# A graph network's edge counts: from a stage of their own into the edge loop

## What was changed

Counts inside the edge loop, eight items a step, an f32 first layer.

There are now 208 groups of eight items, one in each step of the edge loop. Their products go to two PSUM banks (6 and 7), of up to five windows each; so the edge weights have one bank in place of two, and the hidden layer one in place of two. The first layer is one f32 product in place of three bf16 ones, and the attributes are loaded once in place of three times. ScalarE loses `pack_attrs` and gains two copies out of the banks in each step; VectorE loses `attr_rest` and gains the one-hot rows (`hots_lo`, `hots_key`) and the carry; four buffers of nine windows take the place of two of 32, and their stores stand on the SyncE queue between the loads of attributes, four steps behind. `KEEP`, a number of products that nobody reads, is 0.

```diff
-SLOTS = P // WIN
+PER_BANK = BANK // VW
+SLOTS = 9
 GI = SLOTS - 1
-NGR = -(-(NCH + NWIN - 1) // GI)
+NGR = NG
+NSTG = 4
+KEEP = 0
...
-        WQ = 6 * BANK
+        WQ = 5 * BANK
+        CNT = 6 * BANK
...
-                    pack_attrs(1 - j % 2)
+            def counts_out(j):
+                act.wait_ge(items_in, 1)
...
+                act.wait_ge(stage_free, 1)
...
+                n = PER_BANK * VW
+                a.copy(stage_c[:, j, 0:n], ps[:, CNT:CNT + n]).then_inc(bank_free[0], 1)
+                a.copy(stage_c[:, j, n:GCOLS], ps[:, CNT + BANK:CNT + BANK + GCOLS - n]).then_inc(chain_o, 1)
...
+            def hots(dst, n, e, g, buf):
+                shape = [P, GI, n // 2, 2]
+                return v.tensor_tensor(pairs(dst[:, buf, :, :]), pairs(iota_b[:, 0:n].unsqueeze(1)).to_broadcast(shape),
+                                       e[:, ds(g * GI, GI), :].unsqueeze(2).to_broadcast(shape), ALU.is_equal)
...
+            def carry_on(at, j):
+                dve.wait_ge(cnt_out, 1)
...
+                v.tensor_tensor(first, first, stage_c[:, (j - 1) % NSTG, ds(at, VW)], ALU.add).then_inc(chain_c, 1)
...
-                b = WQ + (j % 2) * BANK
+                b = WQ
+                at = load_carry(gi - 1) if carry else None
...
-                if make is not None and attrs_too:
-                    attr_rest(j % 2, 1, A_AT[1])
+                if more:
+                    hots_lo(gi + 1, j + 1)
...
-                if make is not None and attrs_too:
-                    attr_rest(j % 2, 2, A_AT[2])
+                if more:
+                    hots_key(gi + 1, j + 1)
...
+                if carry:
+                    carry_on(at, j - 1)
...
-            dve.sem_inc(wq_free, 2)
+            dve.sem_inc(wq_free, 1)
...
+            def count(g, j):
+                at = load_regs(ET.PE, off_row, g * GI, GI, CNT_TOP)
+                pe.wait_ge(hot_ready, 1)
...
+                    if i % (PER_BANK - 1) == 0:
+                        b = i // (PER_BANK - 1)
+                        pe.wait_ge(bank_free[b], 1)
...
+                        t.matmul(ps[:, CNT + b * BANK:CNT + b * BANK + VW], zeros_bf[0:1, 0:P], zeros_bf[0:1, 0:VW],
                                  start=True, stop=False, skip_group_check=True)
...
+                    t.matmul(ps[:, ds(at[i] + CNT, VW)], lo_c[:, j % 2, i, :], key_c[:, j % 2, i, :],
+                                    start=False, stop=True, skip_group_check=True)
...
-                for s in range(3):
-                    last = t.matmul(ps[:, HID + gb * BANK:HID + (gb + 1) * BANK], w_in3[:, s, :],
-                                    attrs_b[:, gb, :], start=(s == 0), stop=(s == 2))
+                t.matmul(ps[:, HID:HID + BANK], w_in[:], attrs_t[:, gb, :], start=True, stop=True).then_inc(hid_mm, 1)
...
+            def step_pe(e, j, scatter=True):
+                n = 2 * G if scatter else G
+                tiles = load_regs(ET.PE, t_rows[:].rearrange("p n s g -> p (n s g)"), e * 2 * G, n, NT - 1)
+                edge_weights(j, tiles[:G])
+                hidden((j + 1) % 2, j)
+                count(e, j)
+                if scatter:
+                    scatter0((j - 2) % STEPS, tiles[G:])
...
+            with sp.Fori(2, NB) as it:
+                body_in(it, lambda j: store_counts(it * STEPS - STEPS + j, j))
```

More of the change, by code:

```diff
@@ L41 @@
 VW = WIN * NT
-SLOTS = P // WIN
 FAR = 1 << (VW - 1).bit_length()
-PITCH = 8 * BANK // SLOTS
-PER_BANK = BANK // PITCH
+PER_BANK = BANK // VW
+SLOTS = 9
 GI = SLOTS - 1
+SKIP = BANK - PER_BANK * VW
 NWIN = -(-N // WIN)
-NGR = -(-(NCH + NWIN - 1) // GI)
-NPOS = NGR * SLOTS
+NGR = NG
+NPOS = NGR * GI
 KC = NPOS // P
-HALF = 32
-UNITS = SLOTS // HALF
 GCOLS = SLOTS * VW
-CPITCH = (GI * NGR + 2 * SLOTS - NCH + SLOTS) * VW
+NSTG = 4
+KEEP = 0
+CNT_TOP = (SLOTS - 1) * VW + SKIP
+CPITCH = (GI * NGR + 3 * SLOTS - NCH) * VW
 DB = 448
@@ L62 @@
 NS3 = 3
-assert NPOS % P == 0 and NBLK * DB >= N and NBLK * BLKC <= CPITCH
+assert NPOS % P == 0 and NPOS >= NCH + NWIN - 1 and NSTG == STEPS and NBLK * DB >= N and NBLK * BLKC <= CPITCH
 def gnn(nc, x, src_rows, dst_rows, ew_rows, attrs, w_rad1, b_rad1, w_rad2, b_rad2, w_sph1, b_sph1, w_sph2, b_sph2,
@@ L119, in gnn @@
         ring, o = cut(edge_mem, o, [P, RING, P])
-        stage_c, o = cut(edge_mem, o, [P, 2, GCOLS])
+        stage_c, o = cut(edge_mem, o, [P, NSTG, GCOLS])
         lo_e, o = cut(edge_mem, o, [P, NPOS, 2], bf16)
@@ L125, in gnn @@
         src_e, o = cut(edge_mem, o, [P, NIP], i32)
+        lo_c, o = cut(edge_mem, o, [P, 2, GI, P], bf16)
+        key_c, o = cut(edge_mem, o, [P, 2, GI, VW], bf16)
         base_row, o = cut(edge_mem, o, [1, NGR])
@@ L144, in gnn @@
         c_cmp, o = cut(edge_mem, o, [P, 2, NPOS], bf16)
-        assert o <= RING * P + 2 * GCOLS
+        assert o <= RING * P + NSTG * GCOLS
         o = 0
@@ L160, in gnn @@
         ew_e, o = cut(node_mem, o, [P, NIP])
-        t_row, o = cut(node_mem, o, [1, NIP], i32)
+        t_rows, o = cut(node_mem, o, [1, NG, 2, G], i32)
         c_row, o = cut(node_mem, o, [1, NIP], i32)
@@ L166, in gnn @@
         zeros_bf, o = cut(node_mem, o, [1, BANK], bf16)
-        w_in, o = cut(node_mem, o, [PA, P])
-        w_in3, o = cut(node_mem, o, [PA, 3, P], bf16)
+        w_in, o = cut(node_mem, o, [F, P])
         b_in, o = cut(node_mem, o, [P, 1])
@@ L291, in gnn @@
         hot_ready = sem("hot_ready")
-        hot_used = sem("hot_used")
+        hot_free = sem("hot_free")
+        items_in = sem("items_in")
+        bank_free = [sem(f"bank_free{i}") for i in range(2)]
+        chain_o = sem("chain_o")
         cnt_out = sem("cnt_out")
+        chain_c = sem("chain_c")
         cnt_carried = sem("cnt_carried")
+        stage_free = sem("stage_free")
         cnt_stored = sem("cnt_stored")
@@ L385, in _ @@
             n = 0
-            for dst, s in (*((w_in[r:r + F8, 0:D], w_rad1) for r in A_AT),
-                           *((w_in[r + F8:r + F, D:2 * D], w_sph1) for r in A_AT),
+            for dst, s in ((w_in[0:F8, 0:D], w_rad1),
+                           (w_in[F8:F, D:2 * D], w_sph1),
                            (b_in[0:D, :], b_rad1.rearrange("(d a) -> d a", a=1)),
@@ L414, in _, with store_counts @@
                              kv_rows[:, i * TG:(i + 1) * TG, :]).then_inc(rows_written, 16)
[L417 to L422, removed]
+            def store_counts(g, j, first=False):
+                sp.wait_ge(cnt_carried, 1)
+                sp.sem_inc(cnt_carried, -1)
+                if not first:
+                    sp.wait_ge(cnt_stored, 16)
+                    sp.sem_inc(cnt_stored, -16)
+                    sp.sem_inc(stage_free, 1)
                 to, = load_regs(ET.SP, to_row, g, 1, CPITCH - GCOLS)
-                sp.dma_start(c_dram[:, ds(to, GCOLS)], stage_c[:, g % 2, :]).then_inc(cnt_stored, 16)
+                sp.dma_start(c_dram[:, ds(to, GCOLS)], stage_c[:, j, :]).then_inc(cnt_stored, 16)
             def load_attrs(gb, chunks):
@@ L434, in _, with body_in @@
             sp.wait_ge(items_ready, 1)
-            with sp.Fori(0, NB) as it:
+            def body_in(it, store):
                 for hb in range(2):
@@ L443, in _ @@
                         load_attrs(gb, cs[gb * G:gb * G + G])
+                        if store is not None:
+                            store(hb * 2 + gb)
+            body_in(0, None)
+            body_in(1, lambda j: store_counts(j, j, j == 0))
+            with sp.Fori(2, NB) as it:
+                body_in(it, lambda j: store_counts(it * STEPS - STEPS + j, j))
             load_attrs(0, load_regs(ET.SP, c_row, NI, G, NIP - 1))
-            sp.wait_ge(cnt_stored, 16 * NGR)
+            for j in range(STEPS):
+                store_counts(NG - STEPS + j, j)
+            sp.wait_ge(cnt_stored, 16)
             sp.wait_ge(nodes_start, 1)
@@ L556, in _ @@
                 a.copy(dst[:], ps[:, 0:NPOS].unsqueeze(2).to_broadcast([P, NPOS, 2])).then_inc(keys_out, 1)
[L557 to L566, removed]
             def sqrt_var(n):
@@ L600, in one_hot_nodes, with counts_are_out, body0 @@
                 a.activation(oh_n[:, j, :], d, ACT.Relu, bias=ones[:, 0:1], scale=-1.0).then_inc(ohn_ready, 1)
-            pack_attrs(0)
             one_hot_nodes(0)
             one_hot_nodes(1)
-            def body0(ahead):
+            def counts_out(j):
+                act.wait_ge(items_in, 1)
+                act.sem_inc(items_in, -1)
+                act.wait_ge(stage_free, 1)
+                act.sem_inc(stage_free, -1)
+                n = PER_BANK * VW
+                a.copy(stage_c[:, j, 0:n], ps[:, CNT:CNT + n]).then_inc(bank_free[0], 1)
+                a.copy(stage_c[:, j, n:GCOLS], ps[:, CNT + BANK:CNT + BANK + GCOLS - n]).then_inc(chain_o, 1)
+            def counts_are_out():
+                act.wait_ge(chain_o, 1)
+                act.sem_inc(chain_o, -1)
+                act.sem_inc(bank_free[1], 1)
+                act.sem_inc(cnt_out, 1)
+            def body0(ahead, first=False):
```

(160 more changed lines are left out.)

41 lines of the change are left out of this document (12 added, 29 removed).

## What the kernel has to compute

```python
# first layer (edges): w_ij from 8 + 16 attributes of each edge
w_ij = silu(edge_attr_8 @ W_rad1 + b_rad1) @ W_rad2 + b_rad2
w_ij = w_ij + silu(edge_attr_16 @ W_sph1 + b_sph1) @ W_sph2 + b_sph2
alpha = (q[dst] * w_ij * k[src]).sum(-1) / sqrt(8) * edge_weight
x = layernorm(x + segment_sum(alpha * v[src], dst) / 32)
# second layer (nodes), twice: softmax over each node's edges
logits = leaky_relu(alpha_s[src] + alpha_d[dst], 0.2)
out = segment_sum(h[src] * softmax_per_dst(logits), dst)
```

## Baseline

| what | before |
| --- | --- |
| time, median of 3 runs | 2,901.74 us (2,901.7 to 2,906.31) |
| profiled execution's own time | 2,904.3 us |
| its span | 2,902.5 us |
| PE busy | 2,017.5 us (70%) |
| DVE busy | 2,147.8 us (74%) |
| ACT busy | 1,568.4 us (54%) |
| POOL busy | 1,740.7 us (60%) |
| mean granted clock of TensorE | 0.699 of full speed |

### Its profile

One profiled execution on the slowest core, in us unless ns is written; L12 is line 12 of the kernel. 1 busy time (PEld: TensorE's weight loads), 2 busy tenths in 40 slices (PEclk: granted clock), 3 DMA queues, 4 the chain that ended last, 5 costly groups with the idle time before them and its releaser, 6 DMA issues. The chain is left out here.

```text
span 2902.5 us, 49545 instructions
## 1 busy us (share of the span) xinstructions
PE 2017.5 (70%) x11559; PEld 1157.7 (40%) x11560; DVE 2147.8 (74%) x4538; ACT 1568.4 (54%) x2754; POOL 1740.7 (60%) x1309
## 2 busy tenths in 40 slices
PE   5466566658889988898789863666666736666666
PEld 3233333336666766676566651111111211111112
DVE  4544444438888888888888868888888488888884
ACT  1133333345555555554555524777878648777784
POOL 7588200007777777777777003777777547777774
PEclk6555555557676677667876766888888868888887
DMA  2355444434444444443444250111111101111000
GB/s 57 99 200 206 185 170 170 179 143 112 109 108 110 109 107 110 110 110 108 108 109 109 66 237 21 79 79 80 79 79 79 79 0 79 79 79 80 0 0 11
DMA packets 148480, 293.24 MB, mean 101 GB/s; under 512 B 35082, under 2 KB 112554, under 8 KB 139930
## 3 DMA queue, kind: packets, MB, share of 16 engines
q1 hardware_dynamic: 120250, 234.39, 22.3%
q0 software_dynamic: 28128, 57.66, 7.8%
HBM read 204.08 MB, written 87.86 MB: 101 GB/s over the span
## 5 line engine op out<-in xcount | busy, mean ns | idle before, releaser
L495 POOL DMA_INDIRECT edge_mem<-table,edge_mem x832 | 915.7, 1101 | 612.1 <-DVEq L901 339.3
L532 POOL TENSOR_TENSOR node_mem<-node_mem 128x896 f32<-128x896 f32 x350 | 727.3, 2089 | 216.3 <-ACT node_mem L625 151.6
L1060 DVE SCALAR_TENSOR_TENSOR node_mem<-ps,edge_mem 128x448 f32<-128x448 f32 x700 | 410.5, 616 | 154.4 <-ACT ps L634 137.0
L634 ACT ACTIVATE ps<-node_mem 128x448 f32<-128x448 f32 x700 | 434.8, 622 | 143.8 <-POOL node_mem L532 92.0
L625 ACT ACTIVATE node_mem<-node_mem 128x448 f32<-128x448 f32 x700 | 458.3, 656 | 0.0
L1035 DVE SCALAR_TENSOR_TENSOR ps<-edge_mem,node_mem,ps 128x448 f32<-128x448 f32 x672 | 414.9, 678 | 0.0
L1332 PE MATMUL ps<-node_mem 128*64 128x448 f32 x700 | 290.6, 674 | 177.9 <-DVE node_mem L1060 149.4
L1332 PE MATMUL ps<-node_mem,x 128*64 128x448 f32 x700 | 290.3, 683 | 171.8 <-DVE node_mem L1060 141.8
L1242 PE MATMUL ps<-edge_mem,node_mem 128*128 x2496 | 304.8, 224 | 89.8 <-PEq L1235 84.5
L1213 PE MATMUL ps<-node_mem 128*128 128x100 bf16 x1612 | 255.2, 273 | 156.9 <-issue 152.4
L564 ACT COPY edge_mem<-ps 128x400 f32<-128x400 f32 x416 | 169.9, 530 | 339.1 <-PE ps L1213 339.1
(11 more groups left out here) (223 smaller groups left out, 2506.8 us busy)
## 6 DMA issues: line engine op xcount, KB each, us to landing
c_dram<-edge_mem SPq DMA_DIRECT2D x52, 1600.0 KB, 5.3
edge_mem<-c_dram SPq DMA_DIRECT2D x14, 5600.0 KB, 16.0
node_mem<-attrs SPq DMA_DIRECT2D x836, 44.0 KB
node_mem<-ds_dram SPq DMA_DIRECT2D x104, 256.0 KB
edge_mem<-table,edge_mem POOLq DMA_INDIRECT x832
table<-edge_mem SPq DMA_DIRECT2D x5, 320.0 KB, 3.9
x<-x SPq DMA_DIRECT2D x1, 768.0 KB
out<-edge_mem SPq DMA_DIRECT2D x1, 768.0 KB
```

The costliest lines, as they stand in the source:

```text
L495: g.indirect_dma_start(ring[:, i % RING, :], None, table, bass.IndirectOffsetOnAxis(src_e[:, i:i + 1], 0)).then_inc(g_sem[q % 4], 16)
L532: g.tensor_tensor(t_s[:, k % 3, :, :], t_s[:, k % 3, :, :], n_s[:, bb % 2, :, :], ALU.subtract).then_inc(sub_done, 1)
L634: a.activation(e_ps(k)[:, h, :], t_s[:, k % 3, h, :], ACT.Exp, bias=as02[:, h, hi:hi + 1], scale=0.8).then_inc(exp_done, 1)
L1060: v.scalar_tensor_tensor(by_win(p_s[:, k % 2, h, :]), by_win(e_ps(k)[:, h, :]), BIG, cblk[bb % NS3][:, :, hi, :], ALU.min, ALU.mult).then_ ...
```

## Measured

About level: a run takes 0.17% more time than it did.

The changed kernel takes 2,908.18 us (median; 2,905.35 to 2,914.02), the kernel before 2,901.74 us. The ratio is 1.0017, with a 95% interval of 1.0009 to 1.0025: 0.2% slower, where 9% less was forecast. The profiled execution's span is 2,912.2 us.

The account below looks back on a forecast made before the run. PE was to bound the loop at 6.3 us a step: starting near 115 us, 208 steps take 1,310 us, ending near 1,430 instead of 1,699, 265 us less. Predicted: 2,640 us, between 2,530 and 2,790.

Parts of the forecast that it names:

- the 6.3 forecast: Edge loop: each of 208 steps takes 6.3 us, 6.05 of PE work plus an estimated 0.25.
- The count stage: Ahead of the edge loop: its 506 us (115 to 621 us) go away, their work moving into the steps.
- The node stage: Behind the edge loop: untouched by the change.
- DVE is off the bound: Edge loop: DVE's work per step stays about even, 5.1 us, below PE's 6.3 us.
- The gathers: Edge loop: they come to 5.4 us a step, no longer run ahead, but stay below PE's 6.3 us.
- The eight count products: Edge loop, on PE: eight products of 0.158 us add 1.27 us to a step.
- 0.25 was allowed: Edge loop, on PE: zeroing products, a second register load and waiting for the single weights bank add 0.25 us a step.
- The sum: Edge loop, PE's work per step: 4.57 us, less 1.23, plus about 1.44 and 1.27, makes 6.05 us.
- the three old products of the first layer: Edge loop, on PE: dropping these bf16 products takes 1.23 us off a step.
- the f32 first layer: Edge loop, on PE: one f32 product of 512 columns costs about 1.44 us, +0.2 us against the bf16 products it replaces.
- the strongest way to the other side: Edge loop: PE's clock stays at 0.50, a step's 6.05 us become about 8.2, kernel about 3,020 us; slower: 0.06.
- denser work on PE speaks against it: Edge loop: the reason given against PE's clock staying at 0.50 for the whole loop; no size given.

## Review

### Why the prediction was wrong

**The main cause.** The loop became bound by PE, as forecast, but PE ran the whole loop at half its clock: 0.50 of 2.4 GHz, busy 289.52 of 300 us, against 0.68 in the loop before. A product more in each step was paid in full there (0.41 us a step, 86 us in all), and products that the change doesn't touch took longer. A step took 7.6 us on average instead of the 6.3 forecast. The loop starts 512 us earlier (its first product at 123.4 us and not 635.5) and takes 515 us longer (1,584 us for 208 steps, where it took 1,069); the kernel takes 2,908.2 us, and not 2,640. That the two cancel to 0.2% is chance. With the count products left out and all else of the change kept, the kernel took 2,561.9 us: so these products cost about 346 us of the 515, and the rest of the change, at the clock of 0.50, about 170. How much of it all is the clock's alone, no run shows; the one that raised it to 0.59, with counts and all, gained 48 us.

**What was right.** The count stage went away whole, and the loop starts at about 123 us (115 forecast). The node stage is about the same (1,198 us from the loop's last product before, 1,205 after, in the profiled executions). DVE is off the bound: 4.12 us busy in a step (164.72/40) and 3.4 us of waiting. The gathers wait for the ring, not the other way. The eight count products with their two zeroing products take 1.17 us, where 1.27 was put for the eight alone. Without them a step is 1.66 us shorter, more than 1.17: on average between 1,000 and 1,300 us the twelve products that make q then take 1.20 us in place of 1.47 from start to start, and the scatter (the products that add the messages) 0.77 in place of 1.11 with the wait behind it, while the f32 product takes 1.98 in place of 1.87.

**Right by luck.** PE's idle time in a step is 0.26 us, where 0.25 was allowed for the single bank, which PE would have to wait for, the second load of registers and the zeroing products. But what PE waits for is its sequencer, which loads registers between the scatter and the next q products: in all 39 of these waits from 1,000 to 1,300 us, DVE had given the bank back at least 1.9 us before the sequencer came to it (in one step, at 1,003.9 and 1,005.8 us).

**The step that failed.** The sum took every product at the price that it had in the kernel before, and so at the clock of before: 4.57 us of PE in a step, less 1.23 for the three old products of the first layer, plus 1.44 for the f32 one and 1.27 for the counts, 6.05 us. From start to start of the groups of products, a step came to 7.40 us (7.24 us of PE busy, 289.52/40). The terms: the work that the change doesn't touch (q products, bias, edge weights, scatter) was put at 3.34 us (4.57 less 1.23) and takes 4.36 us (1.50 + 0.19 + 1.76 + 0.91); the f32 first layer was put at 1.44 us and takes 1.87. Those two are 1.45 us too little. Of this, 0.18 us is the subtraction's: the 1.23 us are a busy time that overlaps the neighbours', and from start to start the three old products took 1.05 us on average between 1,000 and 1,300 us. Where a run shows both levels, the price goes with the clock: with the f32 first layer on 128 rows, the edge weights took 1.05 us at 1.00 where they take 1.83 at 0.50, and with the counts left out as well, that f32 product took 0.91 us from start to start at 1.00. The prices were means over full and half clock in a loop whose PE work the change made different.

**Why the clock was low.** The prediction named the half clock as the strongest way to the other side, left 0.06 for all that is slower, and set it aside with "denser work on PE speaks against it". That sentence is the error: a PE that was busy 96% of the time wasn't granted the full clock for it. Two parts of the change go with the low clock, and no run that took only one of them away brought it back to 0.68. With the f32 first layer on 128 rows in place of 24, 104 of them with zero weights and everything else the same, the clock rose to 0.59 and the kernel took 2,860.0 us. With the count products left out and 24 rows, it stayed at 0.50. With the counts left out and 128 rows, it rose to 0.73, above the 0.68 of the kernel before. With the counts in place and a first layer of three bf16 products, in number and type as before but on other values, it was 0.51 to 0.54 on 120 rows and 0.50 on 24. One more dense product in each step that nobody reads left it at 0.50 and cost 86 us. In the kernel before, the count stage by itself stood at 0.50 too, and its neighbour, the loop with three products of 120 rows and no counts, at 0.68. So the rows of one product are shown to matter, with and without counts, and the counts are shown to matter at 128 rows. Why they do stays open.

The Trainium skill ("TensorE: Matmul & The Clock Gate", Part 1) describes a gate with two levels, half and full, that is set by how busy the PE array has been, with half as the idle state. The trace agrees on the levels: windows of 2 us inside one level show 0.50 or 1.00. It doesn't agree that half means idle, as long as busy is read off the profile's PE row: 289.52 of 300 us at 0.50. The Trainium skill's first page ("Trainium Kernel Development and Optimization", Performance Expectations) calls the busy time of matmuls a bad metric for how close a kernel is to roofline, the best that it could reach, because they are pipelined. This case bears the warning out, though by the clock and not by pipelining: the row that looked best (9 tenths in 21 slices) was the one at half the clock.

**The rival's size.** The way to the other side was worked out as 6.05 us times 0.68/0.50, 8.2 us a step, and a kernel of 3,020 us; the products came to 7.40 us. That scaled everything with the clock, but not everything scales. The twelve q products took 1.62 us at 1.00 and 1.68 us at 0.50. And the 1.27 us of the counts had been read in the count stage, at 0.50 already: to scale them once more added 0.46 us.

**What stays open.** Whether the changed kernel, with counts and all, would be fast at full clock no run shows, as none kept it there; the nearest, with 128 rows, had a step of 6.45 us that was at full clock in its first part only. And the clock isn't the whole of it: without counts, on 128 rows and at 0.73, a step still took 5.66 us, where the loop before took about 5.2 at 0.68. There PE was idle for 0.66 us a step ahead of the q products, in nearly all cases behind its sequencer's load of registers and not for the bank of edge weights.

### What to carry to other kernels

A product's duration in a profile holds for the clock at which it was taken: before adding such prices up, read the granted clock of the stretch, and ask whether the change keeps the products that went with the higher clock. Here, three products on 120 rows gave way to one f32 product on 24, short one-hot products were mixed in, and everything else on the engine ran at the lower clock. A stage that is merged into a loop isn't free where the loop is bound by the engine that does its work: PE had 35 us in 300 to spare in the loop before, 0.6 us a step, and the counts came to 1.17 us on its timeline and cost 1.66. And a wait that the profile puts at a semaphore need not be for it: look at when the semaphore was given, and at what the engine's sequencer did until then.

### What the runs showed of the hardware

- Rows with zero weights raised the clock: 24 to 128 rows in one f32 product of 512 columns, with no other difference, took the mean from 0.50 to 0.59 (0.50 to 0.73 without count products) and made the kernel 48 us (39 us) faster.
- TensorE was busy 96% of 1,585 us at the lower level: 1.2 GHz (0.50) from 123 to 1,708 us.
- The twelve q products, right-hand sides at addresses from registers, behind a wait, took 1.6 to 1.7 us at either clock level; PE's sequencer works on its registers once for each of them, and both start about 0.13 us apart. It isn't a fixed price: without counts they took 1.20 us on average from start to start at 0.50. The four f32 products of 64 columns (eight instructions) took 1.05 us at 1.00 and 1.83 us at 0.50.
- A load of registers on PE's sequencer took 0.6 to 1.5 us, and PE stood idle behind it: 28 of 29 waits ahead of the q products in the run without counts on 128 rows.
- The f32 product of 512 columns on 24 rows took 1.87 us from start to start at 0.50; three bf16 products of the same columns and rows in its place made a step 0.54 us shorter (112 us over 208 steps).
